# First value projection in the other PSUM half, first large weight loaded in two halves, new order of the first quarter

## The edit

The value projection of element 0 writes `half_a` instead of `half_b` and no longer waits for the copy of the keys. The load of A is split: chunks 0 to 3, then chunks 4 to 7 on a semaphore of their own, both behind the turned x of element 0. The order of the loads, and the first part of each engine's order, are new. In the value projection's waits, `v_done` moves from `out0(0)` to `project_k(1)` and `keys_values(1)`. Stores are written out in the same order as before.

```diff
@@ -211,7 +211,7 @@
         ps_a = [half_b, half_a, half_a, half_a]
         ps_bc = [half_b, half_b, half_b, half_a]
         all_banks = [True, False, False, True]
-        v_bank = [1, 2, 2, 2]
+        v_home = [(half_a, 2), (half_a, 2), (half_a, 2), (half_a, 2)]
 
         def bank_of(b, g):
 
@@ -243,7 +243,7 @@
 
 
         const_in = sem("const_in"); bf_in = sem("bf_in"); router_in = sem("router_in")
-        aw_in = sem("aw_in"); bw_in = sem("bw_in"); rows_in = sem("rows_in"); weights_in = sem("weights_in")
+        aw_in = sem("aw_in"); aw_rest_in = sem("aw_rest_in"); bw_in = sem("bw_in"); rows_in = sem("rows_in"); weights_in = sem("weights_in")
         x_in = [sem(f"x_in{i}") for i in range(B)]
         xT_in = [sem(f"xT_in{i}") for i in range(B)]
         ctx_loaded = [sem(f"ctx_loaded{i}") for i in range(B)]
@@ -330,18 +330,19 @@
                 sp.dma_start(out[c, :, half], rows_x[c][:, half]).then_inc(stored, 16)
 
 
+            load_ctx(0)
+            load(const[:, :], packed[:, :], const_in)
+            load_ctxT(0)
+            load_x(0)
+            load_ctx(1)
+            load_x(1)
             load(flat(probs0[:, :, :])[0:ROUTER, 0:T + EXPERTS], router[:, :], router_in)
-            load(const[:, :], packed[:, :], const_in)
-            load_ctx(0)
-            load_ctx(1)
-            load_x(0)
-            load_ctxT(0)
             load_ctxT(1)
-            load_x(1)
-            load(aw, AwT[:, :, :], aw_in)
             load_xT(0)
+            load(aw[:, 0:NCH // 2, :], AwT[:, 0:NCH // 2, :], aw_in)
+            load(aw[:, NCH // 2:NCH, :], AwT[:, NCH // 2:NCH, :], aw_rest_in)
+            load_xT(1)
             load_x(2)
-            load_xT(1)
             load(const_bf[:, :], packed_bf[:, :], bf_in)
             load(bw[:, :, :], BwT[:, :, :], bw_in)
             load_x(3)
@@ -352,9 +353,14 @@
             load_ctxT(3)
             load_xT(3)
             load(row_const[:, :], rows.partition_broadcast(P), rows_in)
...
             after(stored, 16 * 2 * B)
 
 
@@ -386,6 +392,8 @@
                     first = agk[:, 0, :]
                 else:
                     pool.wait_ge(colsum_done, j - 1)
+                    if j == NCH // 2:
+                        pool.wait_ge(aw_rest_in, 16)
                     first = colsum[:, :]
                 G.tensor_tensor(colsum[:, :], first, agk[:, j, :], ALU.add).then_inc(colsum_done, 1)
 
@@ -455,8 +463,8 @@
 
             fill()
             rstd_rows(0)
+            add_chunks(1)
             rstd_rows(1)
-            add_chunks(1)
             add_chunks(2)
             add_chunks(3)
             add_chunks(4)
@@ -548,7 +556,7 @@
                 act.wait_ge(sum_done[i], n + 1 - (2 if i == 0 else 0))
                 A.activation(nm[i][:, n:n + 1], sums[i][:, n:n + 1], ACT.Copy, scale=-1.0 / T).then_inc(mean_done[i], 1)
 
-            passed_by = {}
+            passed_by = {(2, 0): (1, 2), (0, 2): (2, 1), (2, 1): (0, 1), (1, 2): (2, 2), (3, 0): (1, 3), (0, 3): (3, 1), (2, 2): (0, 2), (1, 3): (2, 3), (3, 1): (1, 4), (2, 3): (3, 2), (3, 2): (2, 4)}
 
             def spread(i, n):
 
@@ -615,7 +623,7 @@
             def copy_v(a):
                 act.wait_ge(v_mm, a + 1)
                 need(act, vT_done, 2 * a)
-                A.activation(v_pad[:, PADL:PADL + T], wide(ps_a[a], v_bank[a]), ACT.Identity, bias=bias[:, 2:3]).then_inc(v_done, 1)
+                A.activation(v_pad[:, PADL:PADL + T], wide(*v_home[a]), ACT.Identity, bias=bias[:, 2:3]).then_inc(v_done, 1)
 
             def copy_q(b, part):
 
@@ -662,31 +670,31 @@
                 act.wait_ge(qT_mm[h], 3 * i + 2)
                 A.activation(tanh_v[h], gate_v[h], ACT.Tanh, scale=0.5).then_inc(act_tanh[h], 1)
 
+            exp_k(0)
+            copy_k(0)
             tanh_gates()
-            copy_k(0)
-            exp_k(0)
-            exp_k(1)
             copy_v(0)
             exp_q(0)
+            exp_k(1)
+            copy_k(1)
             exp_q(1)
-            copy_k(1)
+            keep_x1(0)
             sum_x(2)
-            keep_x1(0)
             mean(1, 0)
+            keep_colsum()
+            mean(0, 2)
             spread(1, 0)
-            keep_colsum()
             exp_routes(0)
             keep_x1(1)
             mean(1, 1)
+            spread(1, 1)
             sum_x(3)
-            spread(1, 1)
             copy_zT(0)
             exp_routes(1)
             copy_zT(1)
             keep_x2(0)
             mean(2, 0)
             spread(2, 0)
-            mean(0, 2)
             spread(0, 2)
             norm2(0)
             copy_q(0, 0)
@@ -840,7 +848,7 @@
             def keys_values(a):
 
                 pe.wait_ge(ek_done, a + 1)
-                if a >= 2:
+                if a >= 1:
                     pe.wait_ge(v_done, a)
                 for j in range(NCH):
                     mm = nc.tensor.matmul(ps_a[a][:, 3, 0:P + 1], key_buf[a][:, j * P:(j + 1) * P], ctxT_in[a][:, j, :],
@@ -852,8 +860,6 @@
                 pe.wait_ge(eq_done, a + 1)
                 pe.wait_ge(kvs_done, a + 1)
                 pe.wait_ge(k_done, a + 1)
-                if a == 0:
-                    pe.wait_ge(v_done, 1)
                 for j in range(NCH):
                     col = (j % 2) * 2 * P
                     mm = nc.tensor.matmul(ps_a[a][:, j // 2, col:col + P + HEADS], query_buf[a][:, j * P:(j + 1) * P], kvs[a][:, :],
@@ -885,6 +891,7 @@
                     pe.wait_ge(sum_done[2], a)
                 if a == 1:
                     pe.wait_ge(gk_done, 1)
+                    pe.wait_ge(v_done, 1)
                 halves(ps_a[a], 1, wk, ctx_in[a % 2][:, :], k_mm)
 
             def rank_down(a, j):
@@ -896,6 +903,8 @@
                         pe.wait_ge(gk_done, 1)
                     if a == 1:
                         pe.wait_ge(colsum_in, 1)
+                if a == 0 and j == NCH // 2:
+                    pe.wait_ge(aw_rest_in, 16)
                 for n in range(2):
                     cols = slice(n * NR // 2, (n + 1) * NR // 2)
                     mm = nc.tensor.matmul(routed(a, cols), norm_buf[a][:, j * P:(j + 1) * P], agk[:, j, cols],
@@ -922,10 +931,11 @@
 
             def project_v(a):
                 if a == 0:
-                    pe.wait_ge(k_done, 1)
+                    pe.wait_ge(ctx_loaded[0], 16)
+                    pe.wait_ge(const_in, 16)
                 else:
                     pe.wait_ge(zT_done, a + 1)
-                halves(ps_a[a], v_bank[a], wv, ctx_in[a % 2][:, :], v_mm)
+                halves(*v_home[a], wv, ctx_in[a % 2][:, :], v_mm)
 
             def project_q(b):
                 pe.wait_ge(xn2_done, b + 1)
@@ -1025,34 +1035,34 @@
                                           start=(j == 0), stop=(j == NI - 1))
                 mm.then_inc(down_mm[h], 1)
 
-            router_keys()
             spread_max(0)
             project_k(0)
-            project_k(1)
+            project_v(0)
             spread_max(1)
-            project_v(0)
+            router_keys()
             keys_values(0)
             out0(0)
+            project_k(1)
             keys_values(1)
+            turn_x1(0)
+            rank_down(0, 0)
             out0(1)
-            rank_down(0, 0)
             rank_down(0, 1)
-            turn_x1(0)
             rank_down(0, 2)
             rank_down(0, 3)
             rank_down(0, 4)
+            sum_columns()
             rank_down(0, 5)
             rank_down(0, 6)
-            sum_columns()
-            turn_x1(1)
             rank_down(0, 7)
             rank_down(1, 0)
+            turn_x1(1)
             rank_down(1, 1)
             rank_down(1, 2)
+            turn_z(0)
             rank_down(1, 3)
             rank_down(1, 4)
             rank_down(1, 5)
-            turn_z(0)
             rank_down(1, 6)
             rank_down(1, 7)
             rank_up(0, 0)
@@ -1061,8 +1071,8 @@
             rank_up(0, 3)
             rank_up(0, 4)
             rank_up(0, 5)
+            turn_z(1)
             rank_up(0, 6)
-            turn_z(1)
             rank_up(0, 7)
             rank_up(1, 0)
             rank_up(1, 1)
@@ -1485,21 +1495,21 @@
                 half = slice(n * HALF, (n + 1) * HALF)
                 V.tensor_tensor(rows_x[c][:, half], scaled_down[h][:, half], rows_x[c][:, half], ALU.add).then_inc(last_ready, 1)
 
+            max_k(0)
             prepare()
-            max_k(0)
-            copy_router_keys()
+            shift_k(0)
+            norm0_stats(0)
             max_k(1)
-            norm0_stats(0)
-            norm0_bias(0)
-            shift_k(0)
-            shift_k(1)
             prepare_gates()
             norm0_stats(1)
+            copy_router_keys()
+            norm0_bias(0)
+            scale_kvs(0)
+            shift_k(1)
+            norm_out0(0)
+            add_x(0)
             norm0_bias(1)
-            scale_kvs(0)
-            norm_out0(0)
             scale_kvs(1)
-            add_x(0)
             turn_values(0, 0)
             turn_values(0, 1)
```

(13 more changed lines are left out.)

## The computation

```
x = x + tanh(g_xattn[0]) * linear_attention(layernorm(x), ctx, ctx)   # softmax of q over head width, of k over rows
x = x + tanh(g_ffn[0])   * routed_low_rank(layernorm(x))              # z = x A^T, 16 of 64 experts gated, then B
x = x + tanh(g_xattn[1]) * windowed_attention(layernorm(x), ctx)      # Wq x, Wk ctx, Wv ctx, window of 16
x = x + tanh(g_ffn[1])   * quantized_swiglu(layernorm(x))             # int8-valued gate, up and down products

# inside routed_low_rank
q = x Wq_w^T; scores = q keys^T; gate = softmax of the 16 largest scores, spread over 64 experts
z = x A_w^T (64 experts x 8); out = (z * gate) B_w^T * 2
```

## Baseline

| | |
|---|---|
| time, median of 2 runs | 247.39 us (246.96 to 247.82) |
| time of the profiled execution | 247.89 us |
| its span, slowest core (6) | 246.1 us; all cores 240.0 to 246.1 us |
| mean granted TensorE clock, by core | 0.977 to 0.992 |
| TensorE matmuls busy | 214.7 us, 87% of the span |
| VectorE, ScalarE, GpSimd busy | 58%, 51%, 31% |
| share of the chain that ended last | TensorE 71%, DMA 8%, VectorE 5%, issue 5%, GpSimd 5%, ScalarE 3% |

### Profiler output for the unedited kernel

The page is one execution under the profiler, slowest core; times in us unless marked ns, Lnnn a source line. Parts: engine busy times, 40 slices in busy tenths (PEclk is TensorE's granted clock), DMA queues, the critical chain, the costliest instruction groups (busy, mean ns, idle before and its releaser), DMA issues.

```text
span 246.1 us, 8389 instructions; the slowest of 8 cores (240.0 to 246.1 us)
## 1 busy us (share of the span) xinstructions
PE 214.7 (87%) x3757; PEld 145.2 (59%) x3757; DVE 143.3 (58%) x285; ACT 126.6 (51%) x196; POOL 77.2 (31%) x103
## 2 busy tenths in 40 slices
PE   5597979999999869999969999899999987875962
PEld 5256858744587757687449774376787544432330
DVE  0684914330089651088675148537998785667594
ACT  2065324527949234865276563976945133696330
POOL 1001993103003341121640511343403425365014
PEclk9999999999999967999999999999999999999799
DMA  5999966997820020058000000000001001002004
GB/s 149 274 335 330 317 237 88 144 148 136 250 95 7 3 68 25 0 141 330 4 5 3 5 3 0 0 3 3 3 5 49 4 5 45 3 3 85 0 0 170
DMA packets 5571, 21.37 MB, mean 87 GB/s; under 512 B 528, under 2 KB 656, under 8 KB 4896
## 3 DMA queue, kind: packets, MB, share of 16 engines
q1 hardware_dynamic: 5104, 17.70, 21.9%
q0 software_dynamic: 432, 3.15, 8.5%
HBM read 21.89 MB, written 2.10 MB: 97 GB/s over the span
## 4 chain that ended last, share of the span: by engine, by line
PE 71%; DMA 8%; DVE 5%; issue 5%; POOL 5%; ACT 3%; SPq 1%; DVEq 0%; ACTq 0%
PE half_a L901 10%; PE half_b L953 9%; PE half_a L918 9%; DMA agk<-in_AwT 8%; PE half_b L974 6%; POOL colsum L390 5%; PE half_a L814 4%; PE half_b L814 4%; PE half_b L1003 4%; PE half_a L953 3%; PE half_b L918 3%; PE half_a L974 2%; PE half_a L1003 2%; PE half_a L859 2%; PE half_b L1024 2%
## 5 line engine op out<-in xcount | busy, mean ns | idle before, releaser
L953 PEld LDWEIGHTS half_b<-k_pad,q_exp 64*64 64x64 f32 x768 | 23.4, 135 | 4.7 <-issue 4.7
L953 PE MATMUL half_b<-k_pad,q_exp 64*64 64x32 f32 x768 | 24.8, 220 | 0.0
L421 POOL TENSOR_TENSOR probs<-probs,p_rs 128x512 f32<-128x512 f32 x12 | 12.4, 1047 | 38.8 <-DVE p_rs L1392 38.8
L974 PE MATMUL half_b<-pT,v_exp 32*32 32x32 f32 x1536 | 17.5, 195 | 6.0 <-issue 5.3
L974 PEld LDWEIGHTS half_b<-pT,v_exp 32*32 32x32 f32 x1536 | 15.4, 106 | 9.1 <-issue 8.3
L401 POOL TENSOR_SCALAR ve<-ssq 128x1 f32<-128x1 f32 x14 | 3.0, 218 | 49.2 <-ACT passed L558 48.9
L901 PE MATMUL half_a<-agk,norm_own 128*128 128x288 f32 x64 | 18.3, 441 | 0.0
L628 ACT ACTIVATE q_exp<-half_b,q_bias,q_scale 128x512 f32<-128x512 f32 x24 | 16.4, 790 | 2.9 <-PE half_b L814 2.9
L558 ACT ACTIVATE passed<-rows_x,nm 128x1024 f32<-128x1024 f32 x14 | 16.1, 1148 | 0.4
L1270 DVE TENSOR_REDUCE k_nmax<-ctx_in 128x1 f32<-128x1024 f32 x4 | 4.9, 1217 | 19.4 <-DMA ctx_in<-in_ctx 19.4
L901 PEld LDWEIGHTS half_a<-agk,norm_own 128*128 128x128 f32 x64 | 13.0, 208 | 4.2 <-issue 1.0
(11 more groups left out here) (235 smaller groups left out, 482.1 us busy)
## 6 DMA issues: line engine op xcount, KB each, us to landing
row_const<-in_rows SPq DMA_DIRECT2D x1, 2304.0 KB, 13.4
ctx_in<-in_ctx SPq DMA_DIRECT2D x4, 512.0 KB, 6.4
rows_x<-in_x SPq DMA_DIRECT2D x4, 512.0 KB, 12.9
agk<-in_AwT SPq DMA_DIRECT2D x1, 2048.0 KB, 19.5
bw<-in_BwT SPq DMA_DIRECT2D x1, 2048.0 KB, 20.1
out<-rows_x SPq DMA_DIRECT2D x8, 256.0 KB, 2.2
ctxT_own<-in_ctxT SPq DMA_DIRECT2D x3, 516.0 KB, 7.6
norm_own<-in_xT SPq DMA_DIRECT2D x3, 512.0 KB, 6.5
```

Source lines behind the costliest of these rows:

```text
L421: G.tensor_tensor(w, w, scale.unsqueeze(2).broadcast_to([P, TPB, 2 * HD]), ALU.mult).then_inc(w_done, 1)
L953: mm = nc.tensor.matmul(ps[c, i * 2 * HD:(i + 1) * 2 * HD], q_exp[b][c, t, :], k_pad[b % 2][c, t * HD:(t + 2) * HD], start=False, stop=(i ...
L974: mm = nc.tensor.matmul(ps[c, i * 2 * HD:(i + 1) * 2 * HD], v_exp[b][c, t, :], pT[b][c, t, :], start=True, stop=True)
```

## Forecast, written ahead of the run

The first 40 us were taken as bound by weight load, GpSimd's additions, then TensorE's column sums; additions 2.0 us earlier, offset by two later chunk products, plus 0.5 us for gated rows, gave at most +0.5 us: 247.5 us, range 245.6 to 249.3.

## Measured

The edit cost 1.3% of the run time.

After the change the kernel takes 251.48 us (median of 11 runs, 248.62 to 252.65), the kernel before 247.72 us in the same comparison: a ratio of 1.0128, with a 95% interval of 1.0078 to 1.0179. By that ratio it is slower by some 3.2 us, which is clear of the noise and within 2%. In some executions of every kernel, and in most of those on the chip of the first four experiments (where the kernel before took 265.2 to 267.9 us), the cores of one die or of both were granted 0.81 of the clock for much of the time, so ratios leave such executions out and means of spans such dies, unless it is said. The profiled execution took 250.83 us, its spans are 242.4 to 249.0 us (240.0 to 246.1 before), the mean granted clocks 0.970 to 0.984 (0.977 to 0.992 before).

A forecast was written before the change was run, and what follows sets the result against it.

The forecast's parts named there:

- Within 2%: Whole kernel: time within 2% of the kernel before, chance 0.94; faster or slower by over 2%, 0.03 each.
- The first half of the weights at 22.4 us: Split weight load: first half in at about 22.4 us, 1.7 us earlier than the whole load before.
- The chain of additions ends near 34.2 us, 2.0 us earlier: GpSimd's additions of weight chunks: lose a 0.88 us stretch, gain 0.6 us for the reciprocal root, end near 34.2 us.
- The turned gated rows cost TensorE 0.5 us: After the chunk products: gated rows ready at about 42.6 us, TensorE at 42.1 us, so 0.5 us lost.
- The sum of +0.5 us: All terms of the head together: at most 0.5 us slower, part of it taken up by later waits.
- 34.2 + 0.05 + 1.24: TensorE after the additions: column sums follow at once, then chunk products moved behind them, reaching the same point at 40.3 us.
- The earlier value projection: TensorE's value projection moved earlier: fills time in which TensorE waited anyway; no size of its own given.
- The rival in the prediction: First weight half at 20 us, gate costing TensorE nothing: all after 36 us about 2.5 us earlier, 244.9 us; no separate chance.

The follow-up runs named there:

- the first four experiments: Changed kernel with, in turn: router keys first again; six unused matmuls before the second maximum; fourteen at the start (1.035); keys_values(0) ahead of the second maximum (1.013).

## Looking back

### Why the prediction was wrong

Measured were 251.48 us and a ratio of 1.0128 (1.0078 to 1.0179); forecast were 247.5 us, with a range of 245.6 to 249.3 us. "Within 2%" holds, the number and the range do not.

**The main cause.** In the changed kernel TensorE loses its clock in the head, the first 50 us. On six of eight cores the granted clock fell from 1.00 to 0.50 (1.2 instead of 2.4 GHz) for 3.4 or 6.8 us between 16.9 and 26.5 us, which is 2.84 us of lost work on each of them in the mean; the kernel before stayed at 1.00 there on 16 of 16 cores. The six reach their first up-projection at 51.16 us, the two that kept the clock at 48.15 us, all 16 cores of the kernel before at 47.19 us in the mean. Counted from the matmul of the second key maximum (14.7 to 16.7 us), the six need 35.4 us to that mark and the two 33.1 us. So of the mean delay of 3.2 us at the mark about 1.7 us (6/8 x 2.3) are clock, and the other 1.5 us are order, loads and waits, though only two cores stand for the full clock. The spans show the same for the whole kernel: over 168 cores on dies without a clock of 0.81 the kernel before spans 243.7 us, of which 4.3 us are (1 - clock) x span; over 96 cores the changed one 245.8 us with 6.1 us. Of 2.1 us more, 1.8 us are clock. The metric takes the slowest of eight cores, and there the clock takes more: over executions with no die at 0.81 the span of the slowest core rose from 246.7 us (mean of 19) to 249.5 us (mean of 12), and its (1 - clock) x span from 5.8 to 9.3 us.

**What brings it.** The part of the change that was tested by itself is the place of the router keys, eight matmuls. Before they took 3.7 us at 2.9 us, when TensorE had nothing else; the change sets them behind the second maximum, at 15.1 to 17.3 us, where other work waits for TensorE. The kernel before with only the router table, its matmuls and their copy moved late had stretches at 0.50 on 8 of 8 cores and took 252.7 and 255.9 us beside 246.8 to 250.0 us; it also brought a wait of about 1 us of its own, which may have its part in that. The changed kernel with only the router keys put back had 0.50 on 4 of 8 cores, each for 3.4 us, and won back 2.1 us of the 3.2 us at the first up-projection, 1.3 us of it as lost clock. It did not win back all, so the rest of the new order has a share, and which is open.

**Steps that held.**
- "The first half of the weights at 22.4 us": GpSimd began at 22.1 us (21.3 to 22.7 us on three cores).
- "The chain of additions ends near 34.2 us, 2.0 us earlier": 33.7 us, 2.5 us earlier.
- "The turned gated rows cost TensorE 0.5 us": 0.60 us.
- The sum of +0.5 us came out as +0.7 and +1.2 us on the two cores that kept the clock (first up-projection at 47.87 and 48.42 us against a mean of 47.19). That is luck in part, as it did not come by the way that it was reckoned: see below.

**The step that failed.** The sum set the column sums right behind the additions ("34.2 + 0.05 + 1.24"). It took for granted that TensorE would be waiting when the additions end, and counted its matmuls at the lengths of before. The earlier value projection did go where TensorE would have waited. But the router keys (1.99 us, 3.67 at half clock) and the second key projection (1.88 us), on which the prediction is silent, now stood behind 15 us and in front of `out0(1)`, the attention product of element 1, which with the first chunk products comes ahead of the column sums. On core 2, at full clock, the additions ended at 32.9 us and the column sums began at 34.10; on the slowest core 33.7 and 36.42; on core 0, which had half a clock from 16.9 to 23.7 us, 34.5 and 38.64. So the gain on GpSimd was real and lay off the path on all three, by 1.2 us where the clock held and by 2.7 and 4.2 us where it fell. The term that was missing altogether is the clock; with 3.5 us more of it lost on the slowest core, it is what takes the time out of the range. The kernel before showed nothing but 1.00 on any core in its first 70 us, and 1.00 was carried over to a different sequence of work, although every core of that same trace had one or more stretches of 3.4 or 6.8 us at 0.50 from 87 us on.

**The rival in the prediction** (faster, 244.9 us, by an earlier first half) asked for it at 20 us; GpSimd began on it at 22.1 us. An earlier one would hardly have mattered, as TensorE came 1.2 us or more behind the additions even so.

**What makes the clock fall** is open. The Trainium skill, "TensorE: Matmul & The Clock Gate", section "HAM oscillation — how this bites in real kernels", describes waits of TensorE that let its clock gate fall back to half rate, and the cost as the work behind them done at half rate. The level and the cost agree with this trace (0.50; 3.41 instead of 1.95 us). Within the changed kernel the waits sort the cores: behind the first value projection, the two that kept 1.00 waited 0.64 and 0.99 us for the second maximum, the six that fell 1.32 to 2.75 us, and they fell 0.2 to 3.5 us later. With six unused matmuls in that wait, five of eight cores kept 1.00; with the first keys-and-values product there, a wait of 2.12 us opened at 16.7 to 18.6 us, and all eight cores fell within it. Across kernels waits alone do not sort them: the kernel before waited 1.5 to 2.0 us at some point from 18.1 to 21.1 us on all 16 cores and kept 1.00, and one core with the six unused matmuls fell without any wait since its first matmul at 7.4 us. Nor is it the empty start alone: with the first 7 us filled by steady matmuls all eight cores fell, and for longer. What TensorE did in the first 16 us, with its waits, changes how many cores fall; a rule that would have told which was not found.

### What to carry to other kernels

A clock of 1.00 in the profile before belongs to that sequence of work: an edit that moves matmuls out of the idle start into the busy stretch, or opens a wait of 1 to 3 us there, puts 1.7 or 3.4 us per core at stake in this kernel, and the forecast needs a branch for it, priced on the slowest core. Read granted clock and a mark of progress on every core, not on the slowest alone: here cores 2 and 5 showed what the order cost, and the other six what the clock took. And when the engine ahead of a wait gets 2.5 us faster, check that the waiting engine still arrives first with all the work that was put in front of it.

### What was not expected of the hardware

- The time at 0.50 came in multiples of about 3.4 us: up to 36 us a core without 0.81 had lost 0, 1.71, 3.41, 5.12 or 6.83 us of clock, in every kernel.
- Early matmuls are slow though the granted clock reads 1.00: the router keys took 3.67 us at 2.87 us and 1.99 us at 16.65 us, the first key projection 3.50 us at 9.99 us and the next one 1.88 us. So "1.00" in the first 12 us does not say full speed, and moving the router keys late also made them 1.7 us shorter where the clock held.
- Six unused matmuls behind the first value projection made the spans 6.2 us longer than in the changed kernel, although five of eight cores kept their clock in the head. About half is clock lost later (9.2 against 6.1 us a core), about half TensorE idle with no wait that the profile shows (10.0 against 7.1 us in the mean of eight cores). Why was not tested.
- Whole dies at 0.81 took the same kernel from 247 to 266 us. The Trainium skill, "TensorE: Matmul & The Clock Gate", section "Seeing it yourself", tells of a peak-current limit of a die at 13/16 of the clock (81%) under dense matmuls on several cores. The level agrees with the rows (0.81 in stretch after stretch on four cores of a die); that its cause is current no run here shows.
